# One routed unit of 23 tiles for the second batch element, with another order of work around it

## What was changed

The two units of the second element become one. The shared experts' first step of chunk 3 moves ahead of that unit. The ranks of chunk 3 come earlier in TensorE's list, and the slots made of them earlier in VectorE's. GpSimd makes the router's constants before the first root of the first norm. For the first 8 tiles the second norm's factor is no longer a power on GpSimd: ScalarE takes a square root and VectorE refines it by one Newton step. The other 8 tiles keep the power, in three calls in place of four. The lists of all engines are ordered anew, those of the attention stage too.

```diff
-    UNITS = [(0, 1), (2,), (3,)]
+    UNITS = [(0, 1), (2, 3)]
...
-             ("s", 0, 1), ("r", 6, 0), ("r", 7, 0), ("r", 8, 0), ("r", 9, 0), ("r", 10, 0), ("r", 11, 0),
-             ("r", 12, 0), ("r", 13, 0), ("s", 3, 0), ("s", 3, 1), ("s", 1, 0), ("s", 1, 1), ("s", 2, 0),
-             ("s", 2, 1)]
+             ("s", 0, 1), ("s", 3, 0), ("r", 6, 0), ("r", 7, 0), ("r", 8, 0), ("r", 9, 0), ("r", 10, 0),
+             ("r", 11, 0), ("s", 3, 1), ("s", 1, 0), ("s", 1, 1), ("s", 2, 0), ("s", 2, 1)]
...
-    FACTORS = [(0, 8), (8, 12), (12, 14), (14, 15), (15, 16)]
+    FACTORS = [(8, 12), (12, 14), (14, 16)]
+    ACT_FACTORS = [(0, 8)]
...
+            def half_sd2_tiles(k):
+                t0, t1 = ACT_FACTORS[k]
+                if k == 0:
+                    act.wait_ge(eps_ready, 1)
+                act.wait_ge(mean2_ready, upto_last(MEANS, ACT_FACTORS[k]))
+                nc.scalar.activation(half_sd2[:, t0:t1], mv2[:, t0:t1, 1], ACT.Sqrt, bias=quarter_eps[:, :],
+                                     scale=0.25).then_inc(half_sd2_ready, 1)
...
+            def newton2_inverse(k):
+                t0, t1 = ACT_FACTORS[k]
+                dve.wait_ge(half_sd2_ready, k + 1)
+                made(nc.vector.reciprocal(newton2[:, 0, t0:t1], half_sd2[:, t0:t1]), ("newton2_inverse", k))
...
+            def newton2_factor(k):
+                t0, t1 = ACT_FACTORS[k]
+                after(("newton2_root", k))
+                nc.vector.reciprocal(rstd2[:, t0:t1], newton2[:, 2, t0:t1]).then_inc(rstd2_by_dve, 1)
...
-            rstd1_tile(0)
             link(nc.gpsimd.memset(before16[:, :], 0.0))
```

Here `up(7)` and `up(8)` are shared steps (chunk 0's second, chunk 3's first), `up(9)` to `up(14)` the six groups of the second unit. In VectorE's list the slots of chunk 3 now come before the third product, and the second norm's statistics of the last tiles are spread between the last gathers' sums:

```diff
+            slots_no(3)
+            slots_picked(3)
+            counts(1)
+            slots_sum(3)
             h_step(2)
...
             norm2_var(2)
             norm2_stats(3)
+            norm2_mean(3)
+            routed_first(3, 2, 3, to=True)
+            routed_second(3, 2, 3)
+            routed_first(3, 3, 4, to=True)
+            norm2_apply(0)
+            routed_second(3, 3, 4)
+            norm2_var(3)
             norm2_stats(4)
```

More of the change, by code:

```diff
@@ L100, in attention_moe_block @@
     MEANS = [(t0, t1) for t0, t1 in STATS if any(a <= t0 and t1 <= b for a, b in ACT_PARTS)]
+    VARS = [part for part in STATS if part not in MEANS]
     def upto_last(calls, part):
@@ L179, in attention_moe_block @@
         ve1 = sb("ve1", [P, NT])
+        quarter_eps = sb("quarter_eps", [P, 1])
+        half_sd2 = sb("half_sd2", [P, NT])
+        newton2 = sb("newton2", [P, 3, NT])
         ve2 = sb("ve2", [P, NT])
@@ L413, in _ @@
                                     base=0, pattern=[[1, E], [-1, E]], channel_multiplier=0).then_inc(consts_ready, 1)
-            rstd1_tile(1)
-            rstd1_tile(2)
-            rstd1_tile(3)
+            rstd1_tiles(0)
+            rstd1_tiles(1)
+            rstd1_tiles(2)
+            rstd1_tiles(3)
             xs_with_bv(2)
             xs_with_bv(3)
[L419 to L422, removed]
+            rstd1_tiles(4)
+            rstd1_tiles(5)
             scatter(0, 0)
+            rstd1_tiles(6)
+            rstd1_tiles(7)
             scatter(0, 1)
             scatter(0, 2)
-            rstd1_tile(8)
+            rstd1_tiles(8)
             scatter(0, 3)
-            rstd1_tile(9)
-            rstd1_tile(10)
-            rstd1_tile(11)
+            rstd1_tiles(9)
+            rstd1_tiles(10)
+            rstd1_tiles(11)
             scatter(1, 0)
@@ L434, in _ @@
             scatter(1, 3)
[L435 to L438, removed]
+            rstd1_tiles(12)
+            rstd1_tiles(13)
+            rstd1_tiles(14)
+            rstd1_tiles(15)
             scatter(2, 0)
@@ L566, in _ @@
             exp(0)
+            kq_first(2, ps_z[:, :])
             kq_later(0, 3)
             exp(1)
-            kq_first(2, ps_z[:, :])
+            pT_out(1, 0)
             exp(2)
-            pT_out(1, 0)
             exp(3)
             pT_out(2, 0)
-            kq_later(1, 0)
             exp(4)
             pT_out(3, 0)
+            kq_later(1, 0)
+            kq_later(1, 1)
             pT_out(4, 1)
-            kq_later(1, 1)
             exp(5)
+            x1T_out(0)
+            exp(6)
             pT_out(5, 0)
+            pT_out(5, 1)
+            router_exp(0)
+            pT_out(6, 1)
             v_later(1, 0)
-            exp(6)
-            pT_out(5, 1)
-            x1T_out(0)
             exp(7)
-            pT_out(6, 1)
-            router_exp(0)
             kq_later(1, 2)
@@ L651, in _ @@
             xsT_out(8)
-            xsT_out(9)
             y_group_out(6)
-            xsT_out(10)
             silu_step(10)
-            y_group_out(7)
             y_store(6)
             silu_step(11)
+            xsT_out(9)
+            xsT_out(10)
+            y_group_out(7)
+            silu_step(12)
+            y_store(7)
             y_group_out(8)
+            silu_step(13)
             xsT_out(11)
-            y_store(7)
-            silu_step(12)
             y_group_out(9)
+            silu_step(14)
+            y_group_out(10)
             y_store(8)
+            y_group_out(11)
             y_store(9)
[L666 to L671, removed]
+            y_store(10)
+            y_store(11)
             silu_step(15)
-            y_store(10)
-            y_group_out(12)
-            y_store(11)
             silu_step(16)
-            y_group_out(13)
-            y_store(12)
-            y_store(13)
             silu_step(17)
+            centred(0)
             silu_step(18)
             silu_step(19)
-            silu_step(20)
-            centred(0)
-            silu_step(21)
+            nc.scalar.activation(act_dummy[:, 4:5], warm[:, 0:1], ACT.Sqrt)
+            half_sd2_tiles(0)
             centred(1)
@@ L745, in norm1_mean, with norm1_var @@
                 nc.vector.bn_aggr(mv1[:, ORDER[g], :], stats[:, ORDER[g], :]).then_inc(mv1_ready, 1)
[L747 to L750, removed]
+            def norm1_var(k):
+                t0, t1 = FACTORS1[k]
+                dve.wait_ge(mv1_ready, t1)
+                nc.vector.tensor_scalar(ve1[:, t0:t1], mv1[:, t0:t1, 1], EPS, None, ALU.add).then_inc(var1_ready, 1)
             def norm1_apply(g):
-                dve.wait_ge(rstd1_ready, g + 1)
+                dve.wait_ge(rstd1_ready, 1 + next(k for k, (t0, t1) in enumerate(FACTORS1) if g < t1))
                 t = ORDER[g]
@@ L1098, in norm2_mean, with norm2_less_mean @@
                 made(last, ("mean2", k))
+            def norm2_less_mean(k):
+                g0, g1 = STATS[k]
+                after(("mean2", k))
+                nc.vector.tensor_scalar(less_mean[:, g0:g1], mv2[:, g0:g1, 0], -1.0, None, ALU.mult
+                                        ).then_inc(mean2_ready, 1)
             def norm2_var(k):
@@ L1127, in _ @@
             pT_out(0, 0)
+            norm1_rinv(0)
+            norm1_rinv(1)
             row_max(2)
-            norm1_rinv(0)
             norm1_sum(0)
+            row_max(3)
             norm1_stats(0)
+            norm1_rinv(2)
             v_later(0, 1)
-            row_max(3)
             norm1_mean(0)
-            norm1_rinv(1)
-            norm1_rinv(2)
             norm1_var(0)
             norm1_sum(1)
+            row_max(4)
+            norm1_rinv(3)
+            norm1_sum(2)
             norm1_stats(1)
-            row_max(4)
@@ L1141, in _ @@
             norm1_mean(1)
[L1142 to L1146, removed]
             row_max(5)
-            pT_out(4, 0)
-            row_max(6)
-            norm1_rinv(4)
             norm1_stats(2)
             norm1_mean(2)
+            norm1_var(1)
+            norm1_sum(3)
+            norm1_apply(0)
+            norm1_var(2)
             norm1_stats(3)
-            norm1_var(2)
+            pT_out(4, 0)
@@ L1155, in _ @@
             norm1_mean(3)
-            norm1_var(3)
             norm1_apply(1)
             norm1_apply(2)
+            norm1_rinv(4)
+            norm1_var(3)
             norm1_apply(3)
+            norm1_sum(4)
+            norm1_rinv(5)
+            row_max(6)
             row_max(7)
-            norm1_sum(4)
-            pT_out(6, 0)
-            norm1_rinv(5)
+            router_lmax(0)
             norm1_rinv(6)
-            norm1_stats(4)
-            norm1_mean(4)
-            router_lmax(0)
@@ L1183, in _ @@
-            norm1_stats(5)
+            ahead_next(0, 2)
+            ahead_next(0, 3)
+            ahead_next(0, 4)
+            norm1_mean(4)
+            row_max(8)
             norm1_mean(5)
+            norm1_var(4)
+            norm1_rinv(7)
             norm1_sum(6)
             pT_out(7, 0)
-            ahead_next(0, 2)
-            ahead_next(0, 3)
+            slots_no(0)
             norm1_var(5)
[L1190 to L1193, removed]
+            row_max(9)
@@ L1194, in _ @@
             norm1_apply(4)
[L1195 to L1199, removed]
-            norm1_var(7)
-            row_max(9)
-            slots_no(0)
             slots_picked(0)
```

(278 more changed lines are left out.)

228 lines of the change are left out of this document (73 added, 155 removed).

## The program it belongs to

```python
x = layernorm(x + attention(x))          # Q, K, V 128 wide, causal softmax
scores = softmax(xt @ gate_w.T)          # 8 experts
_, idx = top_k(scores + gate_bias, 2)
weights = take_along_axis(scores, idx, axis=1)
for e in range(8):
    gate_e = sum(where(idx == e, weights, 0.0), axis=1)
    h = silu(xt @ w1[e].T) * (xt @ w3[e].T)
    y = y + gate_e[:, None] * (h @ w2[e].T)
z = silu(xt @ sw1.T) * (xt @ sw3.T) @ sw2.T    # 2 shared experts
x = layernorm(x + y + z)
```

## The kernel as it stood

| quantity | before |
|---|---|
| time, median of 3 runs (lowest to highest) | 148.73 us (148.38 to 148.99) |
| the profiled execution's own time | 147.75 us |
| its span | 146.0 us |
| TensorE matmul busy | 127.4 us, 87% of the span |
| VectorE busy | 98.7 us, 68% |
| ScalarE busy | 68.2 us, 47% |
| GpSimd busy | 82.2 us, 56% |
| chain that ended last, whole span | PE 62%, POOL 9%, DMA 8%, DVE 6% |
| the same chain, 100 us to the end | POOL gathers 24.9%, PE up and down matmuls of routed groups 21.4% and 12.7% |

### Profiler output for the unedited kernel

One profiled execution on the slowest core, in us unless ns is written; L12 is line 12 of the kernel. 1 busy time (PEld: TensorE's weight loads), 2 busy tenths in 40 slices (PEclk: granted clock), 3 DMA queues, 4 the chain that ended last, 5 costly groups with the idle time before them and its releaser, 6 DMA issues.

```text
span 146.0 us, 2921 instructions
## 1 busy us (share of the span) xinstructions
PE 127.4 (87%) x863; PEld 101.1 (69%) x863; DVE 98.7 (68%) x436; ACT 68.2 (47%) x144; POOL 82.2 (56%) x115
## 2 busy tenths in 40 slices
PE   6899999999999999887999999898999999985000
PEld 2366767687877679764999997887999857545000
DVE  5134818988778988786977775472447675898850
ACT  3056553654454547904596454240655441520720
POOL 4000620920467797786771377378777777777740
PEclk9999999999999999999999999999999999999855
DMA  3899999999101111117544736577565365122072
GB/s 89 273 325 310 350 429 413 422 431 415 73 25 56 36 36 60 55 36 215 156 134 139 207 126 205 161 207 201 129 162 146 112 179 133 54 54 54 18 221 69
DMA packets 24560, 25.24 MB, mean 173 GB/s; under 512 B 2272, under 2 KB 21600, under 8 KB 23520
## 3 DMA queue, kind: packets, MB, share of 16 engines
q1 hardware_dynamic: 15056, 17.11, 35.0%
q0 software_dynamic: 2048, 4.20, 10.2%
q10 hardware_dynamic: 7440, 3.75, 8.9%
HBM read 9.91 MB, written 15.14 MB: 172 GB/s over the span
## 4 chain that ended last, share of the span: by engine, by line
PE 62%; POOL 9%; DMA 8%; DVE 6%; issue 6%; SPq 4%; ACT 2%; DVEq 0%; POOLq 0%
PE ps_s L1586 13%; PE ps_s L1480 11%; PE ps_z L1518 10%; POOL y_back L392 8%; PE ps_z L1609 7%; PE ps_t L1495 5%; DMA watt<-in_w_att_dram 3%; PE ps_m L1451 3%; DMA x_in<-xs_scratch 3%; PE ps_m L1532 3%; PE ps_t L1556 2%; SPq L312 2%; PE ps_m L1455 2%; DMA y_back<-ys_scratch,rows_y 2%; SPq L307 2%
## 5 line engine op out<-in xcount | busy, mean ns | idle before, releaser
L381 POOL DMA_INDIRECT xs_scratch<-x,slots x32 | 31.4, 982 | 15.0 <-issue 8.3
L392 POOL DMA_INDIRECT y_back<-ys_scratch,rows_y x32 | 31.1, 972 | 11.9 <-issue 11.9
L357 POOL TENSOR_TENSOR rstd<-ve,minus_half 128x1 f32<-128x1 f32 x16 | 9.0, 568 | 29.2 <-DVE ve L750 29.1
L1011 DVE TENSOR_TENSOR h<-silu,ps_s 128x512 f32<-128x512 f32 (+1 forms) x22 | 14.6, 665 | 13.1 <-ACT silu L528 8.5
L528 ACT ACTIVATE silu<-ps_s 128x512 f32<-128x512 f32 (+1 forms) x22 | 12.9, 585 | 20.0 <-PE ps_s L1579 12.2
L1518 PE MATMUL ps_z<-v,pT 128*128 128x128 f32 x144 | 19.3, 280 | 0.5 <-DVE xs L736 0.5
L1518 PEld LDWEIGHTS ps_z<-v,pT 128*128 128x128 f32 x144 | 17.5, 192 | 3.3 <-ACT pT L501 1.7
L1480 PE MATMUL ps_s<-kT,qT 128*128 128x512 f32 (+3 forms) x48 | 18.3, 493 | 0.0
L494 ACT ACTIVATE probs<-ps_s,negmax 128x128 f32<-128x128 f32 (+7 forms) x16 | 11.9, 743 | 7.9 <-DVE negmax L704 7.8
L704 DVE TENSOR_REDUCE negmax<-ps_s 128x1 f32<-128x128 f32 (+7 forms) x16 | 12.0, 751 | 5.1 <-PE ps_s L1482 5.1
L1579 PE MATMUL ps_s<-x1T,ws 128*128 128x512 f32 x32 | 14.8, 596 | 0.0
(11 more groups left out here) (138 smaller groups left out, 222.7 us busy)
## 6 DMA issues: line engine op xcount, KB each, us to landing
xs_scratch<-y_back SPq DMA_DIRECT2D x2, 4160.0 KB, 20.6
ys_scratch<-y_out ACTq DMA_DIRECT2D x11, 256.0 KB, 2.6
x_in<-xs_scratch SPq DMA_DIRECT2D x29, 64.0 KB, 2.1
x_in<-xs_scratch SPq DMA_DIRECT2D x6, 256.0 KB, 3.4
out_dram<-xs SPq DMA_DIRECT2D x3, 256.0 KB, 2.4
ys_scratch<-y_out ACTq DMA_DIRECT2D x3, 192.0 KB, 3.4
xT<-in_xT_dram SPq DMA_DIRECT2D x2, 256.0 KB, 4.7
xT<-in_xT_dram SPq DMA_DIRECT2D x1, 512.0 KB, 8.8
```

Of the source, the lines that this page charges most:

```text
L381: nc.gpsimd.indirect_dma_start(xs_dram[f // 2], bass.IndirectOffsetOnAxis(slots[:, f, k, t:t + 1], 0), x1[:, CT * f + t, :], None).then_in ...
L392: nc.gpsimd.indirect_dma_start(y_back[:, f, t, k, :], None, ys_dram[u], bass.IndirectOffsetOnAxis(rows_y[:, k, f, t:t + 1], 0)).then_inc(g ...
L1011: nc.vector.tensor_tensor(h[:, h_place(j), 0:w], silu[:, j % 2, 0:w], ps_s[:, j % 2, C:C + w], ALU.mult).then_inc(h_ready, 1)
```

## Timing with the edit

Slower: a run takes 3.4% more time than it did.

The changed kernel takes 153.92 us (median of 4 runs, 152.52 to 154.37) beside 148.56 us of the kernel before (the median with one run more than the 148.73 us above): 1.034 times the time, 95% interval 1.027 to 1.042. The profiled execution is the slowest of the four: it took 154.37 us with a span of 152.6 us. In the experiments one run each of two kernels (shared product first, and the one without the wait for the second unit) was disturbed; it is in the median of four given for it, and not in its ratio.

What follows compares the result with a forecast made beforehand. The prediction took GpSimd's gathers, not TensorE, to set the end: second-element gathers 3.1 us later, less 1.4 given back in the tail, about 1.7 us less a little for earlier constants, so 149.9 us, 8 times in 10 between 147.3 and 151.8.

Steps and rivals of the forecast that it cites:

- The direction: Whole kernel: slower by over 0.5% at chance 0.58, within 0.5% at 0.17, faster by over 0.5% at 0.25.
- What bounds the kernel: End of the kernel before: set by GpSimd's 32 gathers, about 1.25 us apart from 94.66 to 135.2 us, not TensorE.
- the tiles are worth 5 to 6 us: TensorE: the change removes 7 of 53 routed tiles, some 5 to 6 us.
- When the merged unit ends: TensorE, second unit: rows in place at about 94 us, 18.8 us for 23 tiles, end near 112.8.
- The last scatter: GpSimd: sooner slots of chunk 3 take away its idle 5.20 us, so the last scatter ends near 88 us.
- When the second element's gathers start: GpSimd: start near 118.5 us, 5.8 us after the unit's last matmul, 3.1 us later than before; their 20 us follow.
- given back 1.3 to 1.5 us: Tail: fewer powers on GpSimd, sooner factor of tiles 8 to 11, four or more last products before the last landing.
- The attention stage as neutral: Attention stage: the new order of its lists is neutral, within 1 us either way.
- little less: In the sum: an unsized deduction from about 1.7 us for the router's constants being made earlier.

Runs made afterwards that it cites:

- shared product first: Kernel after with the product of chunk 3's second shared step ahead of chunk 1's first weighted add on VectorE, gather rows left behind it: 151.48 us, 1.020 times the kernel before.

## Looking back

### Why the prediction was wrong

The prediction was 149.9 us, 147.3 to 151.8; the kernel took 153.92. The direction was right, the size was not.

**The main cause of the measured 3.4%.** The larger part is the order of VectorE's list. It puts chunk 1's first weighted add, which must wait until 118.68 us for gathered data, ahead of two entries that were ready sooner: the sum that makes the second element's gather rows, and the product on which TensorE's next shared step waits. In the profile TensorE then idles 4.10 us, works on at 1.2 GHz, and VectorE's last work comes late behind it. With those two entries moved ahead of the add, and nothing else changed, the kernel takes 150.01 us in place of 153.92, 1.012 times the kernel before in place of 1.034. The rest is the merged unit: the second element's gathers wait for all of its 23 tiles. With that wait taken away too (the gathers then read the first unit's results, and the second element's are left out) the kernel takes 148.18 us, as before.

**What bounds the kernel: right for the kernel before, as far as can be seen.** I said that GpSimd's 32 gathers, 1.25 us apart, set the end, so that 7 tiles fewer on TensorE would bring nothing. From 119.13 us on the chain of waits of the kernel before runs through the gathers, and it ends (start us, us, what):

```profile
132.98 1.01 POOL y_back L392
...
134.29 2.47 DMA y_back<-ys_scratch,rows_y
...
136.79 0.03 DVE xs L1059
```

With both entries moved and the wait for the second unit taken away the gathers run in an unbroken row, which begins and ends within 0.5 us of the one before, and the kernel is no faster than before (0.999, 0.994 to 1.003), although it does 46 tiles in place of 53. But that kernel's own chain of waits runs through VectorE and TensorE's shared steps, so its time does not show by itself that the gathers hold it. That the tiles are worth 5 to 6 us of TensorE's time was near: in the four profiles of the new lists without the slow stretch it is busy 121.6 to 123.0 us, 4.4 to 5.8 less than the 127.4 before.

**When the merged unit ends: right, with two small misses that cancel.** I put the last matmul of the second unit at 112.8 us, 18.8 us behind its first rows at 94, from the first unit's time for the same 23 tiles; it ended at 113.1 (112.23 + 0.91). TensorE took the unit up at 93.46 and needed 19.7 us. The last scatter, put near 88, ended at 87.5.

**When the second element's gathers start: the first step that failed.** The prediction took over the 5.8 us that lay before between the first unit's last matmul and the first gather, and so had 118.5 us, 3.1 later than before; it was 120.29, 4.9 later, a miss of 1.8 us. The 5.8 us are for a gather that waits for its stores. Where it does wait for them alone, in the kernel with both entries moved, it starts at 118.67. In the kernel after it waited for the gather rows, which VectorE summed only at 119.74. I had read the diff for what each entry costs and needs, but not for what stands in front of it on an in-order engine. In the kernel before the sums of the rows of chunks 2 and 3 were

```profile
113.74 0.21 DVE L999 TENSOR_REDUCE rows_y<-row_picked 128x8 int32<-128x64 f32 x1
...
119.90 0.20 DVE L999 TENSOR_REDUCE rows_y<-row_picked 128x8 int32<-128x64 f32 x1
```

The first was done at 113.95 us, 1.4 us ahead of its need, and the second, which did stand behind a blocked add, at 120.1, over 5 us ahead of its first gather. Merging the units took that slack away.

**The tail, "given back 1.3 to 1.5 us": the larger miss, wrong in sign.** From the last gather's start to the last product's end it took 8.4 us in place of 6.5, 1.9 more, where the prediction had about 1.4 less: a miss of 3.3 us. It assumed that VectorE would wait there for the last landing. It did not: the product for chunk 3's second shared step came at 119.93, TensorE idled 4.10 us for it and then ran its next 16 matmuls in 3.78 us in place of 1.95, at 1.2 GHz, and VectorE, which takes its shared sums from there, entered the tail behind: the first add of chunk 2 was at 135.98, without a wait, where before it was

```profile
126.83 1.14 DVE L1059 SCALAR_TENSOR_TENSOR xs<-y_back,gates,x 128x128 f32<-128x128 f32 x4 [0.37 <-DMA y_back<-ys_scratch,rows_y]
```

So in the kernel after the end does not hang on the late gathers at all, but on VectorE. Moving that one product ahead, alone, brought the kernel to 151.48 us, and VectorE then waited for the landing of gathers again. With the row sum moved too the tail is 5.95 us (143.65 - 137.70), 0.6 better than before and not 1.4. There the last two roots stand on GpSimd behind their variances (0.70 and 0.72 us, with 0.3 between them), and of the eight last products four wait for the root that GpSimd can start only behind its last gather (138.67 to 139.73).

**The attention stage as neutral: right within what can be seen.** The first unit's last matmuls ended 1.2 us later than before (90.13 and 88.88), of which about 0.8 us are four matmuls of a shared step (1.7) now ahead of them in exchange for two groups' transposes (0.9); the rest is within what profiles of the same lists differ by (88.64 to 90.13).

**The sum and the range.** 148.73 and 1.7 make 150.4 us; the "little less" for the earlier constants, some 0.5 us, has no row behind it, and no run shows it. With the two late entries put right, the kernel takes 150.01 us beside 149.9 predicted, which is in part luck: that is 1.8 us more than the kernel before took beside it (148.18), where the prediction had 1.2. The tail's gain was 0.8 us too large in the sum, and the range left no room for the order of the list.

What stays open: how the time of the two moved entries splits. With the row sum alone moved the kernel took 152.22 us, with an interval that overlaps that of the kernel after; of the 3.8 us that its profile gained, 2.9 are the clock's, which stayed at 1.00 there, but two of its four runs had a lower mean clock, as two of the kernel after had. With the product alone moved it took 151.48 us. The entries hang together: the late rows cost little as long as VectorE itself is later than the gathers. And the new root for the first 8 tiles was not run by itself. VectorE's four steps for it take 0.8 us (135.12 to 135.96), and in the kernel after they and ScalarE's root (134.79) are on the chain of waits. In the kernel with both entries moved they lie ahead of a 0.70 us wait for data, so they cost nothing there.

### What to carry to other kernels

On an engine that takes its list in order, price an entry by the wait of the one in front of it. For each entry that another engine needs (rows for a gather, a product for a matmul), look for the last entry ahead of it that waits for a transfer, and move it ahead of that wait if it does not need it. Merging two batches to save padding makes the consumer wait for the larger batch: where the consumer is already the engine that sets the end, as here, the saved tiles bring nothing and the wait costs (1.2% in this kernel).

### What the runs showed of the hardware

TensorE's clock went differently after two idle stretches of nearly the same length. In the kernel after it was idle for 4.10 us; the granted clock fell to 0.50, and the next 16 matmuls took 3.78 us and the 8 behind them 4.76. With the row sum moved ahead it was idle for 3.62 us in the profile; the clock stayed at 1.00, and the same matmuls took 2.05 and 3.60. That is 2.9 us on a chain of waits that was otherwise nearly the same. The four runs of the second kernel fall into two pairs, at a mean clock of 0.95 (150.56 and 151.76 us) and 0.935 (152.70 and 152.67 us); that the slower pair had such a fall is likely and not shown, as only one run was profiled.

From the first to the last of the second element's 16 gathers it took 18.8 to 19.0 us in all six kernels (about 1.26 us from one to the next), with TensorE at full clock, at half clock or idle beside them: the price of a gather here is GpSimd's own 0.95 us (up to 1.09 for some) and 0.30 us between two.
